# Graph turns of a four-layer graph network: chunk steps ahead, warming products, and an earlier layer norm

**Profile.** How to read it: one execution, slowest core, us unless ns; L and a number is a source line. 1 busy time by engine, 2 the same in 40 slices (tenths; PEclk the granted TensorE clock), 3 DMA queues, 4 the chain that set the end, 5 groups by cost and what they waited for, 6 DMA issues and landing times. The chain is left out here.

```text
span 2598.6 us, 64835 instructions
## 1 busy us (share of the span) xinstructions
PE 2243.3 (86%) x26865; PEld 1800.6 (69%) x26865; DVE 1904.7 (73%) x4276; ACT 1459.5 (56%) x2842; POOL 491.3 (19%) x472
## 2 busy tenths in 40 slices
PE   5787787887877869989989989999999999999978
PEld 3466565665665747777787688788778678778758
DVE  5786776876866656887787688688688688688454
ACT  3766766766767545366266267257258258248204
POOL 2455554644644000000000000000000000000010
PEclk9697787887887969899899899899999989989986
DMA  5666665665665710160170160071062052052015
GB/s 173 187 204 189 193 193 176 200 197 175 207 184 160 228 41 2 63 230 2 40 254 2 34 228 34 26 230 40 18 210 68 18 193 85 18 167 87 2 59 155
DMA packets 210070, 323.01 MB, mean 124 GB/s; under 512 B 63346, under 2 KB 137202, under 8 KB 209778
## 3 DMA queue, kind: packets, MB, share of 16 engines
q1 hardware_dynamic: 209778, 318.88, 39.0%
HBM read 301.99 MB, written 16.84 MB: 123 GB/s over the span
## 5 line engine op out<-in xcount | busy, mean ns | idle before, releaser
L554 PE MATMUL acc<-vec,mat 128*128 128x130 f16 x4096 | 439.5, 225 | 30.6 <-DVE vec L1401 23.3
L1017 POOL TENSOR_TENSOR mat<-scr,mat 128x512 f16<-128x512 f32 (+3 forms) x320 | 370.1, 1162 | 403.6 <-ACT mat L791 403.6
L556 PE MATMUL acc<-vec,mat 128*128 128x65 f16 x4096 | 426.2, 196 | 0.0
L554 PEld LDWEIGHTS acc<-vec,mat 128*128 128x128 f16 x4096 | 381.2, 100 | 35.4 <-DVE vec L1401 24.7
L556 PEld LDWEIGHTS acc<-vec,mat 128*128 128x128 f16 x4096 | 372.8, 100 | 5.8
L629 PE MATMUL acc<-cat,scr 128*128 128x130 f16 x2048 | 356.1, 220 | 15.4 <-DVE scr L1328 15.4
L629 PE MATMUL acc<-vec,scr 128*128 128x130 f16 x2048 | 355.6, 221 | 0.0
L629 PE MATMUL acc<-vec_d,cols 128*128 128x130 f16 x2048 | 355.4, 220 | 0.0
L868 ACT ACTIVATE scr<-cols,s2st 128x512 bf16<-128x512 f32 x512 | 328.2, 714 | 9.2 <-PE acc L629 7.8
L827 ACT ACTIVATE mat<-tp 128x512 f16<-128x512 f32 x365 | 216.3, 597 | 166.4 <-PE tp L538 165.8
L1222 DVE SCALAR_TENSOR_TENSOR mat<-tp,mat 128x512 f16<-128x512 f32 x365 | 248.3, 688 | 69.8 <-ACT mat L827 53.1
(11 more groups left out here) (247 smaller groups left out, 4690.0 us busy)
## 6 DMA issues: line engine op xcount, KB each, us to landing
rows<-in_adj_dram SPq DMA_DIRECT2D x384, 512.0 KB, 4.8
cols<-in_adj_dram SPq DMA_DIRECT2D x96, 512.0 KB, 5.5
cols<-in_adj_dram SPq DMA_DIRECT2D x32, 384.0 KB, 4.5
rows<-in_adj_dram SPq DMA_DIRECT2D x32, 256.0 KB, 2.6
x_scratch<-xt SPq DMA_DIRECT2D x16, 512.0 KB, 3.1
v_scratch<-yred SPq DMA_DIRECT2D x8, 520.0 KB, 2.9
mat<-v_scratch SPq DMA_DIRECT2D x8, 520.0 KB, 6.3
cat<-in_x_dram SPq DMA_DIRECT2D x8, 512.0 KB, 4.4
```

Source lines behind the costliest of these rows:

```text
L554: pe.matmul(a[:, o:o + 2 * D], mat[:, j, i, 0, :], vec[:, j, :], start=(j == 0), stop=False, skip_group_check=True)
L556: ins = pe.matmul(a[:, o:o + D], mat[:, j, i, 1, :], vec[:, j, 0:D], start=False, stop=(j == NB - 1), skip_group_check=True)
L1017: pool.tensor_tensor(mat[:, n, m0:m1, 1, :], k_f32_b[:, ck % 2, 0:(m1 - m0) * P].rearrange("p (i c) -> p i c", c=P), mat[:, n, m0:m1, 0, : ...
```

**Starting point.**

| | before |
|---|---|
| profiled execution, us | 2600.42 |
| its span, us | 2598.6 |
| PE busy | 2243.3 us (86%) |
| DVE busy | 1904.7 us (73%) |
| ACT busy | 1459.5 us (56%) |
| POOL busy | 491.3 us (19%) |
| mean granted TensorE clock | 0.887 |

**Reference program.**

```python
def _L0_gnn_ref(x, W, U, w_scale):
    Ws = 0.5 * (W + jnp.swapaxes(W, -1, -2))
    A = jax.nn.sigmoid(U @ U.T)
    K = Ws * A[None, :, :]
    deg = jnp.maximum(K.sum(axis=-1), EPS)
    d = jax.lax.rsqrt(deg)
    K = K * d[:, :, None] * d[:, None, :]
    return w_scale * jnp.einsum('bnm,bmc->bnc', K, x)

h = jnp.maximum(_layernorm(x, axis=-1), 0.0)
x = x + _L0_gnn_ref(h, adj, L0_gnn_U, L0_gnn_w_scale)
```

**Patch.**

`AHEAD`, the number of chunk steps run ahead, stays 2 for TensorE's place between the last `upper` calls. Behind these, chunk steps 2 and 3 of the next graph are now issued too (`SHOWN`), followed by ten products of a zero matrix 128 wide with 512 columns into the bank of `y_ps` (`WARM_Y`). ScalarE takes the sigmoid of chunk 2 and VectorE its sum at the turn. `v0_done` now counts each half of the vector, and the first row block waits for the second half only at its ninth block. The load of the next graph's input waits for the scaled vector (`dh_done`), not for its low part. The six parts of the layer norm go from chunks 13, 16, 19, 22, 27, 30 to 3, 4, 5, 6, 8, 10. `stay_warm` is moved up, unchanged.

```diff
-        LN_AT = (13, 16, 19, 22, 27, 30)
-        AHEAD = 2
+        LN_AT = (3, 4, 5, 6, 8, 10)
+        AHEAD, SHOWN, WARM_Y = 2, 4, 10
...
-                sp.wait_ge(v0_done, b)
+                sp.wait_ge(dh_done, b * 2)
                 sp.dma_start(h, xv[b]).then_inc(x0_in, 16)
...
+            def stay_warm(bank, n):
+
+
+                for _ in range(n):
+                    pe.matmul(bank.rearrange("p (i c) -> p i c", c=P), zeros16[:, :],
+                              ident16[:, :].unsqueeze(1).to_broadcast([P, CB, P]), start=True, stop=True)
...
                 elif i == 0:
-                    pe.wait_ge(v0_done, b + 1)
+                    pe.wait_ge(v0_done, b * 2 + 1)
...
                 for j in range(NB) if part is None else range(CB * part, CB * part + CB):
+                    if i == 0 and j == 8:
+                        pe.wait_ge(v0_done, b * 2 + 2)
...
             def k_graph(b):
                 for ck in range(NCH):
-                    if b == 0 or ck >= AHEAD:
+                    if b == 0 or ck >= SHOWN:
                         k_step(b, ck)
...
                     if b + 1 < B and 1 <= t <= AHEAD:
                         k_step(b + 1, t - 1)
                     upper(b, u)
+                if b + 1 < B:
+                    for ck in range(AHEAD, SHOWN):
+                        k_step(b + 1, ck)
+                    if b > 0:
+                        pe.wait_ge(y_read, (b - 1) * NQ + NQ)
+                    stay_warm(y_ps, WARM_Y)
...
# ScalarE, k_batch
-                    if (b == 0 or ck >= AHEAD) and ck < NCH:
+                    if (b == 0 or ck > AHEAD) and ck < NCH:
                         k_sig(b, ck)
...
                     act.activation(vec[:, s, 0:C], tmp[:, s, 0:C], ACT.Copy, scale=VEC_SCALE).then_inc(v0_hi, 1)
+                if b + 1 < B:
+                    k_sig(b + 1, AHEAD)
...
# VectorE, k_batch
-                    if (b == 0 or ck >= AHEAD) and ck < NCH:
+                    if (b == 0 or ck > AHEAD) and ck < NCH:
                         k_sum(b, ck)
...
                     dve.wait_ge(v0_hi, b * 2 + (half + 1))
-                    ins = dve.scalar_tensor_tensor(out=vec[:, s, C:2 * C], in0=tmp[:, s, 0:C], scalar=VEC_SCALE,
-                                                   in1=vec[:, s, 0:C], op0=ALU.mult, op1=ALU.subtract)
-                ins.then_inc(v0_done, 1)
+                    dve.scalar_tensor_tensor(out=vec[:, s, C:2 * C], in0=tmp[:, s, 0:C], scalar=VEC_SCALE,
+                                             in1=vec[:, s, 0:C], op0=ALU.mult, op1=ALU.subtract).then_inc(v0_done, 1)
                 if b + 1 < B:
-                    for ck in range(1, AHEAD):
-                        k_mul(b + 1, ck)
+                    k_mul(b + 1, 1)
+                    k_sum(b + 1, 2)
```

More of the change, by code:

```diff
@@ L567, in h_transposed @@
                     ins.then_inc(ht_t, 1)
[L569 to L574, removed]
             def split_product(dst, hT_part, w_hi, w_lo, h_stationary):
```

**Predicted.** VectorE was taken to limit past the turn, its fillable slack bounding the gain at about 5 us a graph, not both gains added. Seven turns at 4.7 us give 33 us: 2570 us expected, within 2548 to 2592.

**Outcome.** Change in run time: -1.7%.

The changed kernel takes 2553.42 us, median of 4 runs (2547.89 to 2561.83), beside 2600.02 us of the kernel before on the same chip (2595.59 to 2604.17). The ratio is 0.9829, 95% interval 0.98 to 0.9857: faster by 46.6 us.

What follows compares the result with a forecast made beforehand.

Steps and rivals of the forecast that it cites:

- Five us a turn on TensorE: At each turn between graphs, the filled wait and higher clock together save TensorE about 5 us.
- 2.5 us for the clock: First two row blocks after the wait, run at or near full clock: 5.04 us become about 2.5.
- 0.6 for the split wait: Row blocks may begin once the first half of the vector is there, some 0.6 us sooner.
- 2.2 for the two steps: Two chunk steps leave the busy TensorE stretch behind the wait: 2.2 us at low clock, less at full.
- The forecast's 5.04 us: Time of the first two row blocks at low clock in the kernel before, from 432.75 to the next transposes.
- The two gains are not to be added, since VectorE limits further on: Past the turn VectorE bounds, so its fillable slack caps the TensorE and norm gains at about 5 us a graph.
- the 4.7 us a turn of the sum: Gain taken for each of seven turns, 33 us in all.
- VectorE's work is unchanged: VectorE's work as a whole stays the same, so only the idle time it fills is gained.
- The early norm fills idle time: Norm moved to chunks 3 to 10, where VectorE idles 2.3 us in ten, 6.4 in the ten before; filled time is gained.
- the slower side of the forecast: Norm packed into few chunks delays chunk sums, TensorE stalls, clock falls: 3 us a turn lost, 2625 us; chance 0.08.
- The warming products: Ten products and two chunk steps fill most of TensorE's 7 us wait, so row blocks begin near full clock.

**Why the prediction was right, and where its sum fell short.**

The forecast was 2570 us, within 2548 to 2592, for a kernel that went from 2600.0 to 2553.4 us (ratio 0.9829, interval 0.98 to 0.9857). The direction and the range held, though the measured time lies near the range's lower end; the gain was given as 33 us and measured as 46.6. That the time lies inside is owed to the width of the range, since two steps of the sum failed.

**The main cause.** TensorE waited 7.05 to 7.4 us at each turn, where one graph follows another, for VectorE's scaled vector. It then ran two row blocks of the product K times vector, mostly at half clock, with the transposes of the next graph's chunk 2 behind them, on which VectorE waited in turn. With the two chunk steps and the warming products in that wait, and the norm left in its old place, the kernel took 2568.3 us: 31.6 of the 46.6 us. The steps alone, with the split wait and the earlier load, gave 18.8 us (2580.2), the warming products 11.9 more. The norm's early place gave the last 14.9 us. This split depends on the order in which the parts are added: beside the steps without warming products the norm's early place gave only 3.1 us (2577.2), and the products gave 23.7 us beside the early norm. About 12 us belong to these two only together.

**Five us a turn on TensorE: right as a sum.** The forecast added 2.5 us for the clock, 0.6 for the split wait and 2.2 for the two steps. In the turn read most closely, the first row block has 0.61 us of idle time before it instead of 7.05, and starts 5.1 us after the start of VectorE's chain instead of 5.7, which is the 0.6 us of the split wait. Row blocks take 1.37 us instead of 2.56. (The forecast's 5.04 us for two of them end at the transposes' first weight load, at 437.79 us; to the first transpose, at 437.86, it is 5.11.) Where VectorE reduces the first row blocks, at chunk 4, the changed kernel is 4.9 us ahead, counted from the turn. The parts were sized less well. The steps with the split wait gave a lead of 3.3 us there, where the forecast had 2.8. The warming products gave 1.5 us more with the late norm and 2.2 with the early one, where it had 2.5.

**The two gains are not to be added, since VectorE limits further on: wrong.** This step failed, and with it the 4.7 us a turn of the sum, which came out as 6.1 to 6.7 (42.4 us over seven periods in the traces, 46.6 in the times). With the late norm and the steps and products the lead over the kernel before is 4.8 us at chunk 4, and also at chunk 10 (4.7), 18 (4.8), 28 (4.8) and the next turn (4.7): chunks 13 to 30, where VectorE is the fuller engine, took nothing of it. VectorE had not been ahead with its own work at the turn: it stood still for 5.80 us there, because, as the order in the trace has it, the sum of chunk 2 waited for transposes behind the two slow row blocks. The lead on TensorE was thus a lead on VectorE as well. A busy share of 9.69 in ten further on says what a stretch costs, not when it can begin.

**VectorE's work is unchanged: wrong.** Over five periods VectorE went from 380.20 to 357.07 us busy with the same operations, 4.6 us a graph; with the norm left late it stayed at 380.00, so the norm's move did this. The norm's operations with two inputs in SBUF fell from 1600 to 1149, 1275 to 684 and 1148 to 686 ns, 3.0 us a graph; its reduction with one such input stayed at 686. The other 1.6 us a graph are the chunk products (763 to 724 ns on average, 40 a graph). In the timeline the 1.60 us ones lie beside GpSimd operations (462.47 us beside two from 460.80 to 463.52 in the kernel before; 423.65 beside one of 1.15 us from 423.55, and the next, in the changed one). The one at 416.32 us, begun between two GpSimd operations (415.42 to 416.09 and from 416.89), took 0.69. The Trainium skill (SBUF — State Buffer, section "SBUF: two separate sides") says that VectorE and GpSimd share one port pair as an exclusive lock, taken by a VectorE operation with two SBUF inputs against a GpSimd operation that reads SBUF, and that the loser waits out the whole instruction. These rows agree, 0.69 us free and 1.60 us against a GpSimd operation of 1.15. Two inputs are not the only case in them: a small operation with a single input (TENSOR_SCALAR, 128x8) took 0.17 us free and 0.57 beside a GpSimd operation. Shorter VectorE work was no gain by itself: with the norm moved early in the kernel before, VectorE was 4.3 us a graph less busy, and the time stayed.

**The early norm fills idle time: right, but not by itself.** It costs what the slower side of the forecast feared: from chunk 4 to 10 the changed kernel takes 18.3 us where the one with the late norm takes 11.2. It wins 2.4 us from chunk 10 to 18 (16.2 against 18.6) and 6.1 from 18 to 28. With 0.2 us in the other stretches that nets 1.6 us in this graph; the mean over seven periods is 1.8. Moved early in the kernel before, the same norm nets nothing: 2598.1 against 2599.9 us, ratio 0.9978 to 1.0012. There chunks 10 to 18 take 17.2 us, at a granted clock of 0.83 with TensorE busy all through, and it loses another 0.7 us before chunk 4. The later load of the norm's input in that kernel is not the reason: VectorE never waited for it.

**The warming products: right in kind, and worth more beside the early norm.** They were worth 11.9 us with the late norm, 23.7 with the early one. In one graph that is 1.4 us against 3.3; 1.1 of the difference lies between chunks 10 and 18, 16.16 us at clock 0.89 with the products and 17.22 at 0.83 without. In that case TensorE has idle time in chunks 4 to 10 while VectorE does the norm (it is busy 14.36 of 18.34 us with the products, 11.62 without), and the clock falls then or soon after. With the products more of the low clock falls inside those chunks (0.81 there, against 0.97 without them), where TensorE has time to spare. Why the clock falls sooner with them is open, and a low clock there does not by itself spare the chunks behind: with ten products and no steps the clock was 0.80 in chunks 4 to 10 and 0.82 again in 10 to 18.

**The products alone do not help.** Ten products with the two steps taken out took 2596.3 us. At three of seven turns they end early, TensorE is idle 4.60 us, and the row blocks run at 0.50 again; at the other four it is idle 2.2 to 2.7 us, and the clock is low under most of the row blocks there too (0.52 to 0.85 in the first 2 us). Yet the changed kernel kept the full clock through 3.0 us of idle time at three turns, so the wait's length alone does not explain it. Thirty products in the same place, which reach the vector, took 2578.4 us. The steps are worth most of the 25.0 us that remain: without them VectorE stands still for 3.44 and 1.59 us before the sums of chunks 2 and 3. About 5 us of the 25.0 are the thirty products' own, which outlast the vector at four turns and hold the row blocks up by 1.0 to 2.1 us.

What the profiled executions differ by behind the last turn, 9.3 us, is not ascribed to the change: nearly the same code took 1760.5 to 1771.4 us there in six other kernels, with and without its parts, against 1755.8 in the changed kernel and 1765.0 in the one before. The seven periods account for 42.4 us, and the remaining 4 of the 46.6 us are within the spread of the runs.

**What to carry to other kernels.**

When one engine waits at a turn, look for what the engine it waits for will want from it right behind the turn, and put that into the wait: here it moved both forward, and the lead of 4.8 us lasted through stretches that VectorE filled. Judge warming products by the granted clock under the real work behind them, at every turn and not at one: the same ten were worth 11.9 or 23.7 us with the steps in front of them, and without the steps the clock under the row blocks was low at all seven turns. Count their time from where they will start, and take it again whenever something before them is moved; too many hold the real work up. Price a VectorE operation by the length that it has at its new place beside GpSimd, those with two SBUF inputs above all, and expect the value of moving it to hang on which engine, at which clock, then bounds the stretch.

**What the runs showed of the hardware.**

The same 128x512 f32 operation on VectorE, with two inputs in SBUF, took 0.69 us alone and 1.60 us beside a GpSimd operation of 1.15 us. A 128x8 one with a single input took 0.17 and 0.57 us. I had taken VectorE's busy time as a fixed amount that a new order cannot change; it changed by 4.6 us a graph.

A full clock was lost again in a wait of 4.60 us: 1.00 in the 3 us behind the chain's start, then 0.55, and 0.50 under the row blocks:

```profile
425.64:428.64 3.00, 0.54 (x3) 0.04 (x1) 2.55 (x15) 0.00 (x0) 0.00 (x0) 1.00 0.76 175
428.64:431.64 3.00, 0.86 (x11) 0.87 (x12) 3.00 (x9) 1.23 (x2) 0.00 (x0) 0.55 0.18 41
```

These are windows of the kernel with ten products and no steps. At another turn of it the clock was 1.00 in a wait of 2.69 us and 0.52 in the 2 us behind. In the changed kernel a wait of 2.98 us had 1.00 before and behind it, at three turns; which of these will happen the runs do not tell.
